# Fused attention and soft mixture-of-experts layer: the projection stage unrolled, its weights split by chunk, its values made with stationary weights, and attention's first inputs loaded in it

**Profiler page.** The page is one execution under the profiler, slowest core; times in us unless marked ns, Lnnn a source line. Parts: engine busy times, 40 slices in busy tenths (PEclk is TensorE's granted clock), DMA queues, the critical chain, the costliest instruction groups (busy, mean ns, idle before and its releaser), DMA issues. The chain is left out here.

```text
span 2770.0 us, 40600 instructions
## 1 busy us (share of the span) xinstructions
PE 2589.9 (93%) x14178; PEld 1808.6 (65%) x14178; DVE 1713.5 (62%) x3567; ACT 1436.7 (52%) x2768; POOL 982.6 (35%) x601
## 2 busy tenths in 40 slices
PE   6997999999999999999696999999999999699998
PEld 5784545454555545553475788888788888588886
DVE  3225777777777777783496544446554454467776
ACT  1221546555555556565487555556554554345453
POOL 6000455655565656566693000000000000245554
PEclk9996999999999999999897999999999999899999
DMA  6444012121111111110597323225432332675453
GB/s 216 163 163 115 22 34 60 44 60 41 49 47 43 49 49 47 43 33 9 172 347 253 112 85 115 100 91 177 135 111 80 114 103 88 217 254 162 124 164 103
DMA packets 204212, 304.34 MB, mean 110 GB/s; under 512 B 39376, under 2 KB 85488, under 8 KB 199792
## 3 DMA queue, kind: packets, MB, share of 16 engines
q1 hardware_dynamic: 200768, 294.72, 34.0%
q0 software_dynamic: 1600, 5.24, 0.5%
q10 hardware_dynamic: 1648, 1.88, 0.2%
HBM read 184.83 MB, written 116.42 MB: 109 GB/s over the span
## 5 line engine op out<-in xcount | busy, mean ns | idle before, releaser
L782 ACT ACTIVATE p_probs<-p_ps_s 128x512 f32<-128x512 f32 (+3 forms) x1280 | 598.3, 537 | 420.6 <-PE p_ps_s L715 413.4
L809 DVE TENSOR_REDUCE p_parts<-p_ps_m 128x1 f32<-128x512 f32 x768 | 477.4, 681 | 126.7 <-PE p_ps_m L703 126.0
L703 PE MATMUL p_ps_m<-p_k_m,p_q 96*128 96x512 f32 (+3 forms) x1280 | 480.2, 405 | 25.2 <-DMA p_q<-q_t 11.7
L715 PE MATMUL p_ps_s<-p_q,p_k_e 98*128 98x512 f32 (+3 forms) x1280 | 461.5, 386 | 29.1 <-DMA p_q<-p_rows 21.8
L672 POOL TENSOR_TENSOR p_added<-p_added,p_probs 128x2048 f32<-128x2048 f32 x88 | 403.2, 4582 | 32.5 <-ACT p_probs L782 23.9
L703 PEld LDWEIGHTS p_ps_m<-p_k_m,p_q 96*128 96x128 f32 x1280 | 247.8, 198 | 234.9 <-DVE p_parts L809 93.8
L715 PEld LDWEIGHTS p_ps_s<-p_q,p_k_e 98*128 98x128 f32 x1280 | 243.3, 195 | 161.9 <-ACT p_probs L782 70.3
L1671 POOL MEMSET p_power<- 128x1 f32 x1 | 0.1, 98 | 891.0 <-POOLq L1849 891.0
L733 PE MATMUL p_ps_c<-p_probs,p_v 128*32 128x512 f32 (+3 forms) x2560 | 306.8, 552 | 1.1 <-ACT p_probs L782 0.7
L813 DVE CUSTOM_DVE_ANT_0 p_masked<-p_ps_m,p_mask 128x384 f32<-128x384 f32 (+3 forms) x512 | 226.2, 487 | 122.5 <-PE p_ps_m L703 120.2
L73 PE MATMUL p_ps_l<-p_xT_hi,p_mu_hi 128*128 128x512 f32 x512 | 207.7, 406 | 16.4 <-DVE p_xT_lo L1500 11.7
(11 more groups left out here) (181 smaller groups left out, 4678.7 us busy)
## 6 DMA issues: line engine op xcount, KB each, us to landing
logits_t<-p_logit SPq DMA_DIRECT2D x32, 1024.0 KB, 5.0
p_lg<-logits_t SPq DMA_DIRECT2D x128, 256.0 KB, 3.7
p_q<-q_t SPq DMA_DIRECT2D x96, 256.0 KB, 4.7
p_w_raw<-L_ffn_W_dram SPq DMA_DIRECT2D x64, 256.0 KB, 5.4
p_so<-slot_out SPq DMA_DIRECT2D x32, 512.0 KB, 6.6
p_x<-L_attn_x_dram SPq DMA_DIRECT2D x8, 1024.0 KB, 6.3
q_t<-p_f_hi SPq DMA_DIRECT2D x32, 256.0 KB, 2.5
q_t<-p_f_lo SPq DMA_DIRECT2D x32, 256.0 KB, 2.6
```

The source lines that it names most:

```text
L703: pe.matmul(ps_m[:, u % M_BANKS, 0:w], q[0:QROWS, qb, h, bass.ts(t, P)], k_m[:, c * BLK:c * BLK + w], start=True, stop=True).then_inc(s_un ...
L715: pe.matmul(ps_s[:, u % ST_BANKS, q0:BLK], k_e[:, bass.ts(kt, P)], q[:, qb, h, q0:BLK], start=True, stop=True).then_inc(s_score, 1)
L782: act.activation(probs[s % RING][:, h, q0:BLK], ps_s[:, u % ST_BANKS, q0:BLK], ACT.Exp).then_inc(s_exp, 1)
L809: dve.tensor_reduce(to, bank, AX.X, ALU.max).then_inc(s_taken, 1)
```

**Old kernel.**

| | value |
|---|---|
| median of 3 runs | 2770.99 us (2770.24 to 2773.05) |
| the profiled execution's own time | 2771.73 us |
| its span | 2770.0 us |
| PE (TensorE matmul) | 2589.9 us busy, 93% |
| DVE (VectorE) | 1713.5 us busy, 62% |
| ACT (ScalarE) | 1436.7 us busy, 52% |
| POOL (GpSimd) | 982.6 us busy, 35% |
| DMA | 304.34 MB, mean 110 GB/s |
| granted clock of TensorE, mean | 0.96 |

**Reference program.**

```python
# x: (2, 2048, 512) f32; 16 heads of 32, 4 groups of keys and values
def attn(x, Wq, Wk, Wv, Wo, bo):
    q = (x @ Wq).reshape(b, n, 4, 4, 32)
    k = (x @ Wk).reshape(b, n, 4, 32)
    v = (x @ Wv).reshape(b, n, 4, 32)
    scores = einsum('bqgsd,bkgd->bgsqk', q, k) / sqrt(32)
    attn = softmax(where(causal, -inf, scores))
    ctx = einsum('bgsqk,bkgd->bqgsd', attn, v).reshape(b, n, 512)
    return ctx @ Wo + bo
# ffn: layer norm, l2 norm, logits = x_n @ mu_n with mu (512, 16, 128),
# softmax over experts (dispatch) and over all slots (combine),
# 16 experts with gelu, and the combination of their outputs
x = layernorm(x + attn(x))
x = layernorm(x + ffn(x))
```

**Modification.** The stage is written out for its 8 blocks instead of looping over pairs. The rows have four buffers instead of two, each block comes in four transfers, and the load of block i+3 is issued ahead of the stores of block i. The first rows are asked for ahead of the weights, and the weights come in chunks of 128 rows: ScalarE makes the high part of each chunk, VectorE the low part. The values are made as the other tiles are, with the weights stationary (12 matmuls of 512 columns); ScalarE copies this transposed tile to SBUF and four transposes on TensorE turn it back, in the next block, after its first two tiles. Keys, queries and values of attention's first iteration get buffers shared by both stages, and SyncE loads them while blocks 4 to 7 of the projection are computed. The squares of mu are made in 8 parts instead of 4, and begin after the second block's rows are transposed.

```diff
-def projections(nc, sems, x, Wq, Wk, Wv, mu, d):
+def projections(nc, sems, x, Wq, Wk, Wv, mu, d, first):
     with ExitStack() as ctx:
         al = Names(nc, ctx, sems)
+        NF, FB, XB = GROUPS + 1, GROUPS + 3, 4
+        VT, V = NF, NF + 1
...
-            for w, a, z in ((Wq, 0, D), (Wk, D, D + P), (Wv, D + P, QKV)):
-                sp.dma_start(w_raw[:, :, a:z], w.rearrange("(c p) n -> p c n", p=P)).then_inc(s_w, 16)
-            def load(blk, j):
-                sp.dma_start(x_in[j][:, :, :], x_b[bass.ds(blk * BLK, BLK), :]
-                             .rearrange("(t p) c -> p t c", p=P)).then_inc(s_x[j], 16)
-            def store(blk, j):
+            def load(blk):
+                if blk >= XB:
+                    sp.wait_ge(s_xt, (blk - XB + 1) * DC)
+                for t in range(4):
+                    sp.dma_start(x_in[blk % XB][:, t, :], x_b[bass.ds(blk * BLK + t * P, P), :]).then_inc(s_x[blk % XB][t], 16)
...
+            def first_loads(c):
+                q, k_m, k_e, v_e = first
+                n = bass.ts(c, BLK)
+                for m in range(NF):
+                    sp.wait_ge(s_ohi[m], 16 * (c + 1))
+                    sp.wait_ge(s_olo[m], 16 * (c + 1))
+                sp.wait_ge(s_ov[c % 2], 16 * (c // 2 + 1))
+                for r in range(3):
+                    sp.dma_start(k_m[r * HD:(r + 1) * HD, n].bitcast(F32), d["k"][0, int(r == 2), bass.ds(0, HD), n]).then_inc(s_first, 16)
+                    sp.dma_start(q[r * HD:(r + 1) * HD, c, :, :].bitcast(F32),
+                                 d["q"][0, 0, int(r == 1), :, n].rearrange("(h p) n -> p h n", p=HD)).then_inc(s_first, 16)
+                    sp.dma_start(k_e[r * HD:(r + 1) * HD, n].bitcast(F32), d["k"][0, int(r == 2), bass.ds(0, HD), n]).then_inc(s_first, 16)
+                sp.dma_start(v_e[:, 4 * c:4 * c + 4, :], d["v"][n, bass.ds(0, HD)].rearrange("(t p) n -> p t n", p=P)).then_inc(s_first, 16)
+            load(0)
+            for c in range(DC):
+                for w, a, z in ((Wq, 0, D), (Wk, D, D + P), (Wv, D + P, QKV)):
+                    sp.dma_start(w_raw[:, c, a:z], w[bass.ts(c, P), :]).then_inc(s_w[c], 16)
+            for blk in range(1, XB):
+                load(blk)
+            for blk in range(NBLK):
+                if 0 < blk and blk + XB - 1 < NBLK:
+                    load(blk + XB - 1)
+                if blk >= QB:
+                    first_loads(blk - QB)
+                store(blk)
+            for m in range(NF):
+                sp.wait_ge(s_ohi[m], 16 * NBLK)
+                sp.wait_ge(s_olo[m], 16 * NBLK)
             for j in range(2):
-                load(j, j)
-            with sp.Fori(0, NBLK // 2 - 1) as i:
-                at = i * 2
-                for j in range(2):
-                    store(at + j, j)
-                    load(at + (j + 2), j)
-            for j in range(2):
-                store(NBLK - 2 + j, j)
-            for m in range(NF):
-                sp.wait_ge(s_ohi[m], 16 + 16 * NBLK)
-                sp.wait_ge(s_olo[m], 16 + 16 * NBLK)
-            for j in range(2):
-                sp.wait_ge(s_ov[j], 16 + 16 * NBLK // 2)
+                sp.wait_ge(s_ov[j], 16 * NBLK // 2)
+            sp.wait_ge(s_first, 16 * 10 * QB)
...
+            pool.wait_ge(s_xt, 2 * DC)
             load_mu(0)
             load_mu(1)
-            for k in range(4):
+            for k in range(8):
...
+            def bank(blk, m):
+                return (FB * blk + m) % 4
+            def free(blk, m):
+                at = FB * blk + m - 4
+                if at >= 0:
+                    b, k = at // FB, at % FB
+                    if k < NF:
+                        pe.wait_ge(s_flo, b * NF + k + 1)
+                    elif k == VT:
+                        pe.wait_ge(s_vt, b + 1)
+                    else:
+                        pe.wait_ge(s_v, b + 1)
+            def transposes(blk):
                 for c in range(DC):
-                    pe.wait_ge(s_xlo, blk * DC + (c + 1))
+                    if blk > 0:
+                        pe.wait_ge(s_xlo, (blk - 1) * DC + c + 1)
                     for t in range(4):
-                        last = pe.transpose(ps_t[:, c, t * P:(t + 1) * P], x_in[j][:, t, c * P:(c + 1) * P], ident[:, :])
+                        if c == 0:
+                            pe.wait_ge(s_x[blk % XB][t], 16 * (blk // XB) + 16)
+                        last = pe.transpose(ps_t[:, c, t * P:(t + 1) * P], x_in[blk % XB][:, t, c * P:(c + 1) * P], ident[:, :])
                     last.then_inc(s_xt, 1)
-            def features(blk, j, ms):
+            def features(blk, ms):
+                j = blk % 2
                 for m in ms:
-                    bank = (FB * j + m) % 4
-                    if m == 0:
-                        pe.wait_ge(s_xlo, blk * DC + 2 * DC)
-                    pe.wait_ge(s_flo, blk * FB + (m + 1))
-                    if m < NF:
-                        for c in range(DC):
-                            w = bass.ts(m, P)
-                            last = three_passes(pe, ps_f[:, bank, :], w_hi[:, c, w], w_lo[:, c, w],
-                                                xT_hi[j][:, c, :], xT_lo[j][:, c, :], c == 0, c == DC - 1)
-                    else:
-                        for t in range(4):
-                            for c in range(DC):
-                                w, n = bass.ts(m, P), bass.ts(t, P)
-                                last = three_passes(pe, ps_f[:, bank, n], xT_hi[j][:, c, n], xT_lo[j][:, c, n],
-                                                    w_hi[:, c, w], w_lo[:, c, w], c == 0, c == DC - 1)
+                    free(blk, m)
+                    for c in range(DC):
+                        if m == 0:
+                            pe.wait_ge(s_xlo, blk * DC + c + 1)
+                            if blk == 0:
+                                pe.wait_ge(s_wlo, c + 1)
+                        w = bass.ts(m, P)
+                        last = three_passes(pe, ps_f[:, bank(blk, m), :], w_hi[:, c, w], w_lo[:, c, w],
+                                            xT_hi[j][:, c, :], xT_lo[j][:, c, :], c == 0, c == DC - 1)
                     last.then_inc(s_f, 1)
-            def pair(at, half, ends):
-                features(at, 0, range(0, 2))
-                transposes(at + 1, 1, half)
-                features(at, 0, range(2, FB))
-                features(at + 1, 1, range(0, 2))
-                if not ends:
-                    transposes(at + 2, 0, half + 1)
-                features(at + 1, 1, range(2, FB))
-            transposes(0, 0, 0)
-            with pe.Fori(0, NBLK // 2 - 1) as i:
-                pair(i * 2, i, False)
-            pair(NBLK - 2, NBLK // 2 - 1, True)
+            def values(blk):
+                free(blk, V)
+                pe.wait_ge(s_vt, blk + 1)
+                for t in range(4):
+                    last = pe.transpose(ps_f[:, bank(blk, V), bass.ts(t, P)], vT[:, bass.ts(t, P)], ident[:, :])
+                last.then_inc(s_f, 1)
+            transposes(0)
+            for blk in range(NBLK):
+                features(blk, (0, 1))
+                if blk > 0:
+                    values(blk - 1)
+                if blk + 1 < NBLK:
+                    transposes(blk + 1)
+                features(blk, range(2, VT + 1))
+            values(NBLK - 1)
...
+            for c in range(DC):
+                act.wait_ge(s_w[c], 48)
+                act.activation(w_hi[:, c, :], w_raw[:, c, :], ACT.Copy).then_inc(s_whi, 1)
+            def split_hi(blk):
                 for c in range(DC):
                     act.wait_ge(s_xt, blk * DC + (c + 1))
-                    act.activation(xT_hi[j][:, c, :], ps_t[:, c, :], ACT.Copy).then_inc(s_xhi, 1)
-            def features_hi(blk, j, ms):
+                    if blk >= 2:
+                        act.wait_ge(s_f, features_to(blk - 2, VT))
+                    act.activation(xT_hi[blk % 2][:, c, :], ps_t[:, c, :], ACT.Copy).then_inc(s_xhi, 1)
...
+            def values(blk):
+                act.wait_ge(s_f, features_to(blk, VT))
+                if blk > 0:
+                    act.wait_ge(s_f, features_to(blk - 1, V))
+                act.activation(vT[:, :], ps_f[:, (FB * blk + VT) % 4, :], ACT.Copy).then_inc(s_vt, 1)
+            split_hi(0)
+            for blk in range(NBLK):
+                features_hi(blk, (0, 1))
+                if blk + 1 < NBLK:
+                    split_hi(blk + 1)
+                features_hi(blk, range(2, NF))
+                values(blk)
...
+            def weights_lo(c):
+                dve.wait_ge(s_whi, c + 1)
+                dve.tensor_tensor(w_lo[:, c, :], w_raw[:, c, :], w_hi[:, c, :], ALU.subtract).then_inc(s_wlo, 1)
+            def split_lo(blk):
                 for c in range(DC):
+                    if blk == 0:
+                        weights_lo(c)
...
-            for c in range(QB):
-                maxima_keys(0, c)
-                queries(c)
```

(135 more changed lines are left out.)

33 lines of the change are left out of this document (7 added, 26 removed).

**Forecast.** The prediction took TensorE to bound the projection stage, where the change acts. Savings of 17 (values) + 15 (row loads) + 7 (start) + 6 (boundary) + 4 (rows of maxima) = 49 us gave 2722 us, range 2710 to 2737.

**Outcome.** Faster: a run takes 1.8% less time than it did.

The kernel takes 2721.88 us (2721.11 to 2724.69), against 2771.01 us for the kernel before in the same comparison: a ratio of 0.9823, 95% interval 0.9806 to 0.984, about 49 us less.

A forecast was written before the change was run, and what follows sets the result against it.

The forecast's parts named there:

- TensorE is the limit: Projection stage: TensorE works nearly without a gap, so savings there reach the kernel's end nearly whole; later stages don't change.
- Values with stationary weights: Projection blocks: one tile of 2.76 us and four transposes of 0.42 us replace 5.30 us; 2.1 us per block, 17 us.
- Row loads: Projection stage: loads three blocks ahead remove 13.8 us of idle TensorE and some 3 us of slower clock per gap: 15 us.
- Start: Kernel start: rows are transposed while weights arrive, so the first tile ends near 23 us rather than 30: 7 us.
- Boundary: Projections to attention: 7.5 us of query load after the barrier goes, the last values take 1.6 us more: 6 us net.
- rows of maxima 4 us sooner: Attention's start: the maxima's rows, queued behind some 18 us of SyncE issues, can leave an estimated 4 us earlier.
- The slower side: Later stages: stalls and a denser first stage cost TensorE clock, 2.5% of 2550 us, giving 2786 us; chance of slower 0.02.

**Why the prediction was right, and which of its terms were not.**

The forecast was 2722 us in a range of 2710 to 2737, and the kernel takes 2721.88 us. That it is so close is luck, as errors cancel: the row loads and the start brought 10 us more than forecast, and the passage from the projections to attention 9 us less. The main cause of the 49 us is TensorE's time in the projection stage: from its first 512-column matmul to the last values it takes 149.0 us instead of 186.5, because no transpose waits for rows any more (20.0 us, measured with the loads alone moved ahead) and the values need fewer matmuls (17.5 us). To this comes a start that is 12.4 us earlier. From the last values to the first rows of maxima that attention hands to SyncE (the boundary below) it is only 0.6 us less: moving attention's first loads brings 2.7 us, and what else changed there costs 2.1 us.

**TensorE is the limit and the stages behind are untouched: right.** In the projections of the kernel after TensorE is busy 148.7 of 149.0 us. From the issue of the first rows of maxima on, both profiled executions take 2530.6 us.

**Values with stationary weights, 17 us: right.** 48 matmuls of 128 columns took 5.30 us a block; 12 of 512 columns take 2.73 us and four transposes 0.44 us (0.42 forecast), seven times within the stretch from the first 512-column matmul to the last values: 8 x 2.57 - 7 x 0.44 = 17.5 us. The stretch is 166.5 us in the kernel before with only the row loads moved ahead, and 149.0 us with the whole change, 17.5 us less. Undoing the values alone in the new kernel lengthened it by 18.5 us. But this form also hands the last values over 1.4 us later and, together with the loads ahead of the stores, lets the last stores bunch: with the old form the boundary was 5.2 us shorter, so at the first rows of maxima the new form is worth 13 us.

**Row loads, 13.8 us of waiting and some 3 us of slow clock behind each gap, together called 15 us: the mechanism right, the size off by 5 us.** Issuing each load ahead of the two buffers' stores, and nothing else, shortened the projections by 20.0 us and the kernel by 19.6 us (2772.27 to 2752.66). Some 14 us are the waits. The term that was too small is the clock: the sum left it 1.2 us, and it cost most of the other 6 us. By the forecast's own words it is more, too: at the low clock a 512-column matmul follows another every 0.43 us instead of 0.23, so 3 us of it lose an estimated 1.4 us, six times over. The trace has it behind three of the six gaps only: the sixteen transposes took 3.21, 3.23 and 3.62 us there, behind the others 1.97 us, and behind the first gap the first two matmuls took 0.78 and 0.63 us instead of 0.47 and 0.39. Each of the three cost 1.7 us, 5.1 us together, and about 1 us stays without a source. The granted clock was 0.59 in the 3.3 us behind the first gap, and that of the whole stretch rose from 0.96 to 0.99 with the gaps gone.

**Start, 7 us: too small.** The forecast had the first tile end near 23 us instead of 30; it ended at 18.7 us, and the first 512-column matmul starts 12.4 us earlier. The step that failed is what GpSimd does meanwhile: the change also lets its loads and squares of mu begin later, and the forecast gave that nothing. With mu begun at once again the first tile ended at 22.0 us, near the forecast: the weights' transfers took some 6 us to land instead of 3.3 to 4.0, the second chunk came late, and the first matmul started at 16.8 us instead of 13.5. That is 3.4 of the 4.3 us by which the first tile beat its forecast. The price of the weights' low part was wrong as well: four parts at 1.7 us each, a quarter of the 6.6 us that it took in one piece. Those 6.6 us held VectorE's waiting for GpSimd, which was squaring mu at the time; a part takes 0.95 us, and only the one that ran beside GpSimd took 2.16 us. Three of the parts lie between the first matmul and the end of the first tile, worth an estimated 2 us (3 x 0.75), which no run isolates. The other 9.0 us of the earlier first matmul are the rows transposed while the weights arrive, the chunks split between two engines, and the smaller pieces of mu.

**Boundary, 6 us net, and rows of maxima 4 us sooner: wrong.** From the last values to the issue of the first rows of maxima it is 26.4 us instead of 27.0. Step by step:

- The wait of 7.5 us for attention's queries goes: right, 7.57 us became 0.04.
- 1.6 us for the longer way of the last values: right, 1.4 us.
- Not foreseen: VectorE's fill of two rows of the key buffer, 1.76 us, was hidden by that wait, and now TensorE waits 1.73 us for it after three matmuls.
- Not foreseen: SyncE issues in one order. It waited for the values of the block before, then issued ten of attention's loads (5 us), and only then the last block's stores, which bunched: the last one was issued 0.9 us after its data was ready and landed after 5.1 us instead of 2.3. With the ten loads issued where SyncE had nothing to do, the boundary fell from 26.2 us, in the unchanged kernel beside it, to 22.7 us. With the loads left in place and the values made by rows, which are ready sooner, the last store went out at once and landed after 2.3 us as well. So it takes both to bunch the stores. Whether the 3.6 us reach the kernel's time is open: with the loads moved it took 2722.89 us, against 2722.42 us.
- The 4 us for the rows of maxima did not exist: before, SyncE was through with its loads at 236.7 us (20 us of issues behind the barrier, where the forecast counted 18) and the rows were ready at 239.3 us. A queue that is empty in time costs nothing, however long it was.

Together: -7.5 + 1.4 + 1.7 + 3.6 = -0.8 us, against the measured -0.6. With attention's first loads put back behind the barrier the kernel took 2724.55 us and the boundary 29.0 us, so moving them brought 2.7 us, not the 7.5 us of the wait and 4 us for the rows of maxima.

**The slower side, a clock lost in all later stages: it did not come.** The mean granted clock is 0.96 in both profiles and the rest is as long as before.

**What to carry to other kernels.**

When a wait is removed, price the work that it hid: here 7.5 us of waiting went, and a 1.8 us fill that it had hidden, 3.6 us of stores pushed together and 1.4 us of a longer way for the last values took nearly all of it back. Loads placed early on an engine that issues in order take their place from the stores behind them, so put them where that engine waits anyway, and look at the last store ahead of the barrier. A duration read from a row is that of the row's company too: the low part of the weights took 2.16 ns per column in one piece with GpSimd at work and 1.24 ns without, and a quarter of it was no estimate for a quarter of the work. And a short wait of TensorE can cost more than itself: six gaps, 13.8 us in all, took 20.0 us.

**What the runs showed of the hardware.**

**VectorE and GpSimd stand in each other's way on SBUF operands.** In the run with only the row loads moved, the cast of the weights took 4.49 us, and 1.76 us in the kernel before, where GpSimd's first square began only after half of it:

```profile
12.65 3.60 POOL L168 TENSOR_TENSOR p_mu<-p_mu 128x2048 f32<-128x2048 f32 x1 [6.34 <-DMA p_mu<-L_ffn_mu_dram]
13.37 4.49 DVE L267 CAST p_w_hi<-p_w 128x3072 fp32r<-128x3072 f32 x1 [13.37 <-DMA p_w<-L_attn_Wv_dram]
```

4.49 - 1.76 = 2.73 us is about what was left of GpSimd's operation when the cast began (16.25 - 13.37 = 2.88 us). In the run with mu at the start, a part of 0.95 us began 1.34 us before GpSimd's operation ended and took 2.16 us. The Trainium skill, page "SBUF — State Buffer", section "SBUF: two separate sides", says that the two engines take a shared pair of ports as a lock for a whole instruction, and the other is blocked and does not share; on VectorE this holds for instructions with two SBUF inputs, and for those in a mode that uses two ports. By that rule both durations are waiting plus the plain duration, 4.64 and 2.29 us, and the traces agree within 0.15 us. It also makes the start of such a kernel in part a matter of who comes first: the same code began its 512-column matmuls at 25.8 us in one execution and at 29.2 us in another. Of these 3.4 us, 1.9 are weights that landed later; the cast took 2.7 us more behind GpSimd, and the low part 1.3 us less.

**A 128-column matmul costs half of a 512-column one.** In this precision, at a granted clock of 1.00, the first follow each other every 0.11 us (5.30 us for 48) and the second every 0.23 us (2.73 us for 12). The Trainium skill, page "TensorE: Matmul & The Clock Gate", section "Back-to-back issue gap", gives about 81 and 131 ns for sustained streams with their weight loads; here it is 110 and 228 ns, and the measurement decides.

**The landing of a store depends on what was issued around it.** The same 256 KB stores of queries took 2.5 us to land (median) before and 5.7 us after. Behind the first block, four row loads or ten of attention's loads now go out directly ahead of them, and they mostly follow each other every 0.5 to 0.8 us instead of in pairs every 2.7 us. In the run with only the row loads moved, one load of 1 MB goes out ahead of each block's stores; the first of them landed after 3.1 to 4.9 us, but the median stayed at 2.5 us. Which counts more, the loads or the bunching that they cause, no run separates. The last values' store took 2.3 us wherever SyncE had caught up, and where it had not 5.1 us in the kernel after, 4.5 us in its repeat and 4.1 us with mu at the start.

**The unchanged code is not equally long each time.** What follows the rows of maxima took between 2528.5 and 2537.1 us in eight profiled executions. The runs don't say why. A difference of a few microseconds therefore shows in the stretch where it arises and not in the total.
